# Relation counts on 128 partitions: one full-height product per chunk in place of two of 16 rows

**Profiler page.** One profiled execution on the slowest core, in us unless ns is written; L12 is line 12 of the kernel. 1 busy time (PEld: TensorE's weight loads), 2 busy tenths in 40 slices (PEclk: granted clock), 3 DMA queues, 4 the chain that ended last, 5 costly groups with the idle time before them and its releaser, 6 DMA issues.

```text
span 1187.4 us, 21759 instructions
## 1 busy us (share of the span) xinstructions
PE 1095.2 (92%) x8337; PEld 839.0 (71%) x8337; DVE 705.0 (59%) x2235; ACT 400.2 (34%) x878; POOL 338.2 (28%) x479
## 2 busy tenths in 40 slices
PE   0899999989999996999999999999999998999980
PEld 0466656668888873667888888666767677888960
DVE  7997877964546463521455452264446564877776
ACT  3766665437565511221112211132222222211124
POOL 7421120110000025653111112664565211354210
PEclk9999999999999997999999999999999999999985
DMA  5210010036798614434454543342343221122003
GB/s 185 78 47 19 19 27 19 14 70 189 177 199 193 171 47 149 119 104 123 153 175 160 167 134 107 98 125 85 103 120 109 79 86 50 50 64 68 23 10 110
DMA packets 114246, 119.51 MB, mean 101 GB/s; under 512 B 55016, under 2 KB 92771, under 8 KB 114126
## 3 DMA queue, kind: packets, MB, share of 16 engines
q1 hardware_dynamic: 94844, 77.59, 23.6%
q0 software_dynamic: 12032, 27.45, 8.2%
q10 hardware_dynamic: 7262, 13.04, 3.2%
HBM read 65.31 MB, written 35.50 MB: 85 GB/s over the span
## 4 chain that ended last, share of the span: by engine, by line
PE 77%; DVE 13%; issue 4%; POOL 2%; DMA 1%; ACT 1%; SPq 1%; POOLq 0%; DVEq 0%; ACTq 0%
PE ps L630 22%; PE ps L589 15%; PE ps L1060 9%; PE ps L2399 8%; PE ps L1031 4%; PE ps L1164 3%; PE ps L1166 3%; PE ps L2441 3%; PE ps L1088 2%; PE ps L1190 2%; PE ps L1170 2%; PE ps L1168 2%; PE ps L1073 1%; DMA adj<-in_dst_rows,adj 1%; PE ps L1217 1%
## 5 line engine op out<-in xcount | busy, mean ns | idle before, releaser
L630 PE MATMUL ps<-big,pairB 128*128 128x250 fp8e4 (+1 forms) x2600 | 285.8, 267 | 3.9 <-issue 3.1
L630 PEld LDWEIGHTS ps<-big,pairB 128*128 128x128 f16 x2600 | 246.2, 98 | 34.5 <-issue 4.0
L2399 PE MATMUL ps<-pairA,adj 125*125 125x512 f16 x625 | 188.6, 384 | 0.2 <-ACT adj L2328 0.2
L942 POOL TENSOR_TENSOR st<-st,mhalf 125x1 f32<-125x1 f32 x76 | 49.1, 646 | 335.9 <-DVE st L1695 335.6
L589 PE MATMUL ps<-adj,pairB 125*128 125x250 fp8e4 (+1 forms) x1300 | 140.0, 267 | 1.2 <-DVE pairB L1757 1.2
L589 PEld LDWEIGHTS ps<-adj,pairB 125*128 125x128 f16 x1300 | 122.9, 98 | 17.0 <-DVE pairB L1757 1.5
L2328 ACT ACTIVATE adj<-ps 125x450 fp8e4<-125x450 f32 (+6 forms) x191 | 97.8, 517 | 81.3 <-PE ps L2441 68.6
L1060 PE MATMUL ps<-pairA,adj 125*125 125x512 f16 x450 | 103.0, 387 | 9.2 <-issue 9.1
L2399 PEld LDWEIGHTS ps<-pairA,adj 125*125 125x125 fp8e4 x625 | 79.2, 139 | 38.1 <-issue 1.7
L1060 PEld LDWEIGHTS ps<-pairA,adj 125*125 125x125 fp8e4 x450 | 62.6, 140 | 47.9 <-issue 14.1
L589 PE MATMUL ps<-adj,pairA 125*128 125x250 fp8e4 (+1 forms) x800 | 84.3, 265 | 2.8 <-issue 2.8
(11 more groups left out here) (370 smaller groups left out, 1834.3 us busy)
## 6 DMA issues: line engine op xcount, KB each, us to landing
t_adjTp<-big SPq DMA_DIRECT2D x25, 416.0 KB, 3.7
big<-t_adjTp ACTq DMA_DIRECT2D x25, 416.0 KB
pairB<-xin SPq DMA_DIRECT2D x98, 64.0 KB, 2.0
t_pairs<-pairA SPq DMA_DIRECT2D x50, 112.0 KB
t_xh<-work SPq DMA_DIRECT2D x13, 256.0 KB
pairB<-in_x SPq DMA_DIRECT2D x5, 640.0 KB, 9.8
t_h0p<-pairB SPq DMA_DIRECT2D x5, 640.0 KB
work<-t_xh SPq DMA_DIRECT2D x25, 128.0 KB
```

What stands on the lines that cost most here:

```text
L630: last = pe.matmul(out, half_pair(k, m, b)[:, FEAT * part + 128 * c:FEAT * part + 128 * (c + 1)], slots[:, s:s + n, m, 0:P, b], start=star ...
L942: g.tensor_tensor(st[:, 9:10], st[:, 8:9], k.mhalf[:, 0:1], ALU.pow).then_inc(S[rstd], 1)
L2399: last = pe.matmul(k.ps[0:P, 6 + t % 2, :], k.adj[:, j, PITCH * i:PITCH * i + P], k.pairA[:, j, :], start=(j == 0), stop=(j == TILES - 1))
```

**Starting point.**

- timed runs, median (lowest to highest): 1167.31 us (1166.71 to 1169.24)
- span of the profiled execution: 1187.4 us
- its own time beside the span: the page gives none other than the span
- TensorE busy: 1095.2 us, 92%
- VectorE busy: 705.0 us, 59%
- ScalarE busy: 400.2 us, 34%
- GpSimd busy: 338.2 us, 28%
- mean granted TensorE clock: 0.979

**Reference program.**

```python
msg = h[edge_src] + relvectors[edge_rel]
red = segment_sum(msg, edge_dst, num_segments=n)
return gru_cell(red, h, w_ih, w_hh, b_ih, b_hh)
```

**Modification.**

`CT16` gets all 128 partitions. The constant matrix `same_rel` gets the 16 relations a second time in columns 32 to 47, so that the counting product, unchanged in shape, leaves the counts on partitions 0 to 15 and again on 32 to 47, and zeros elsewhere. ScalarE copies all 128 partitions. The relation vectors are loaded twice (partitions 0 to 15 and 32 to 47). `rel16` has zeros but for the high part on partitions 0 to 15 and the rest on 32 to 47. `relation_sums` then needs one product of 128 rows for each chunk. The in-degree is a product of 128 rows with a column of 0.5.

```diff
+RELS_LOW = 32
-        self.rel = sb("rel", [RELS, FEAT], F32)
-        self.rel16 = self.rel[:, :].bitcast(F16)
+        self.rel_all = sb("rel", [128, FEAT], F32)
+        self.rel, self.rel_again = self.rel_all[0:RELS, :], self.rel_all[RELS_LOW:RELS_LOW + RELS, :]
+        self.rel16 = self.rel_all[:, :].bitcast(F16)[:, 0:FEAT]
-        self.CT16 = self.CT_all[0:RELS, :, :].rearrange(...)
-        self.one16 = sb("one16", [RELS, 1], F16)
+        self.CT16 = self.CT_all[:, :, :].rearrange(...)
+        self.half16 = sb("half16", [128, 1], F16)
@@ relation_sums
-            for part in range(2):
-                pe.matmul(k.ps[0:128, p % 3, ...],
-                          k.rel16[:, FEAT * part + 128 * c:FEAT * part + 128 * (c + 1)], k.CT16[:, tiles[0]:tiles[-1] + 1, :],
-                          start=(part == 0 and (c == 0 or not far)), stop=far, skip_group_check=far)
+            pe.matmul(k.ps[0:128, p % 3, ...],
+                      k.rel16[:, 128 * c:128 * (c + 1)], k.CT16[:, tiles[0]:tiles[-1] + 1, :],
+                      start=(c == 0 or not far), stop=far, skip_group_check=far)
@@ late_products
-            dve.wait_ge(built["rel_in"], 16)
-            rel = prod[0:RELS, 0:FEAT]
-            own.link(v.tensor_scalar(rel, k.rel[:, :], UP / CNT, None, ALU.mult))
-            own.link(v.tensor_copy(k.rel16[:, 0:FEAT], rel))
-            v.tensor_tensor(k.rel16[:, FEAT:2 * FEAT], rel, k.rel16[:, 0:FEAT], ALU.subtract).then_inc(W["prepared"], 1)
+            dve.wait_ge(built["rel_in"], 32)
+            low = slice(RELS_LOW, RELS_LOW + RELS)
+            high, again, rounded = prod[0:RELS, 0:FEAT], prod[low, 0:FEAT], prod[low, FEAT:2 * FEAT].bitcast(F16)[:, 0:FEAT]
+            v.tensor_scalar(high, k.rel, UP / CNT, None, ALU.mult)
+            own.link(v.tensor_scalar(again, k.rel_again, UP / CNT, None, ALU.mult))
+            v.tensor_copy(rounded, again)
+            own.link(v.memset(k.rel_all[:, 0:FEAT // 2].bitcast(U32), 0))
+            v.tensor_copy(k.rel16[0:RELS, :], high)
+            v.tensor_tensor(k.rel16[low, :], again, rounded, ALU.subtract).then_inc(W["prepared"], 1)
@@ build: sync, gpsimd, vector
-        sp.dma_start(k.rel[:, :], d["relv"][:, :]).then_inc(rel_in, 16)
+        sp.dma_start(k.rel, d["relv"][:, :]).then_inc(rel_in, 16)
+        sp.dma_start(k.rel_again, d["relv"][:, :]).then_inc(rel_in, 16)
-        g.memset(k.one16[:, :], 1.0)
+        g.memset(k.half16[:, :], 0.5)
-        v.tensor_scalar(k.same_rel, k.iota_lo, eighth, None, ALU.is_equal)
+        own.link(v.tensor_scalar(k.same_rel, k.iota_lo, eighth, None, ALU.is_equal))
+        v.tensor_scalar(k.same_rel[:, RELS_LOW:RELS_LOW + RELS], k.iota_lo[:, 0:RELS], eighth, None, ALU.is_equal)
@@ build: counts, in_degree
-            s.copy(k.CT16[:, ORDER[t], :], k.ps[0:RELS, 5, ...]).then_inc(ct_out, 1)
+            s.copy(k.CT16[:, ORDER[t], :], k.ps[:, 5, ...]).then_inc(ct_out, 1)
-            return pe.matmul(k.ps[0:P, 5, ...], k.CT16[:, ORDER[t], :], k.one16[:, :],
+            return pe.matmul(k.ps[0:P, 5, ...], k.CT16[:, ORDER[t], :], k.half16[:, :],
```

More of the change, by code:

```diff
@@ L362, in __init__ @@
         self.CT = self.CT_all[0:RELS, :, :]
-        self.CT16 = self.CT_all[0:RELS, :, :].rearrange("r t c -> r (t c)").bitcast(F16)[:, 0:TILES * P].rearrange("r (t c) -> r t c", c=P)
-        self.one16 = sb("one16", [RELS, 1], F16)
+        self.CT16 = self.CT_all[:, :, :].rearrange("r t c -> r (t c)").bitcast(F16)[:, 0:TILES * P].rearrange("r (t c) -> r t c", c=P)
+        self.half16 = sb("half16", [128, 1], F16)
         self.indeg = sb("indeg", [P, 32], F32)
@@ L1119, in relation_sums @@
                 pe.wait_ge(G["copied"], p - 2)
-            for part in range(2):
-                pe.matmul(k.ps[0:128, p % 3, 2 * P * c:2 * P * c + len(tiles) * P].rearrange("f (t p) -> f t p", p=P),
-                          k.rel16[:, FEAT * part + 128 * c:FEAT * part + 128 * (c + 1)], k.CT16[:, tiles[0]:tiles[-1] + 1, :],
-                          start=(part == 0 and (c == 0 or not far)), stop=far, skip_group_check=far)
+            pe.matmul(k.ps[0:128, p % 3, 2 * P * c:2 * P * c + len(tiles) * P].rearrange("f (t p) -> f t p", p=P),
+                      k.rel16[:, 128 * c:128 * (c + 1)], k.CT16[:, tiles[0]:tiles[-1] + 1, :],
+                      start=(c == 0 or not far), stop=far, skip_group_check=far)
         def gru(p, c, j0, j1):
@@ L1987, in sync @@
         sp.wait_ge(small_in, 48)
-        sp.wait_ge(rel_in, 16)
+        sp.wait_ge(rel_in, 32)
         for t, i in enumerate(ORDER[0:BUILD_MOVES]):
@@ L2332, in counts @@
             act.wait_ge(deg_in, TOLD[(STOP[t] - 1) // BULK])
-            s.copy(k.CT16[:, ORDER[t], :], k.ps[0:RELS, 5, CT_ROOM * (t % 2):CT_ROOM * (t % 2) + P]).then_inc(ct_out, 1)
+            s.copy(k.CT16[:, ORDER[t], :], k.ps[:, 5, CT_ROOM * (t % 2):CT_ROOM * (t % 2) + P]).then_inc(ct_out, 1)
         def degree(t):
@@ L2405, in in_degree @@
             pe.wait_ge(ct_out, t + 1)
-            return pe.matmul(k.ps[0:P, 5, 2 * CT_ROOM + t % 2:2 * CT_ROOM + t % 2 + 1], k.CT16[:, ORDER[t], :], k.one16[:, :],
+            return pe.matmul(k.ps[0:P, 5, 2 * CT_ROOM + t % 2:2 * CT_ROOM + t % 2 + 1], k.CT16[:, ORDER[t], :], k.half16[:, :],
                              start=False, stop=True, skip_group_check=True)
```

**Outcome.** The edit saved 0.85% of the run time.

The changed kernel takes 1158.47 us (median of 4 runs, 1155.54 to 1159.25) against 1167.88 us before (median of 4, 1166.71 to 1169.24). The medians differ by 9.4 us; the ratio of the runs is 0.9915, 95% interval 0.990 to 0.993, which is 9.9 us. Measured twice more, the ratio came to 0.9919 (0.9904 to 0.9934) and 0.9921 (0.9906 to 0.9935). The forecast was 1158.3 us, 9.0 less than before.

The account below looks back on a forecast made before the run. TensorE was taken to set the pace. Savings of 6.5 us (relational layer) + 2.5 (build) + 0 (added work) = 9.0 us off 1167.3 gave 1158.3 us, range 1154.5 to 1165.5 for 8 in 10.

Parts of the forecast that it names:

- The bound: Whole kernel and relational layer: TensorE, busy 92% of the span, sets the pace; VectorE waits 66.0 us for gate products.
- the first visit: First relation sum, at 714.3 us: its 0.30 us saving is absorbed by TensorE's wait for ScalarE's copy, 0.7 us.
- The price of a relation sum: Relational layer: two 16-row products cost 0.40 us a visit, 0.09 lost on each way; one step of 0.108 stays.
- dense visit: Relation sum of a dense group in the relational layer, 250 columns, two matmuls: saves 0.30 us each, 14 such visits.
- The rival that only the products go: Relation sums and in-degree: edge losses stay, only fewer matmuls count, 2.6 us saved, 1164.7 us; chance 14%.
- Term one: Relation sums of the relational layer: full height and one product in place of two save 6.5 us.
- Term two: In-degree products of the build: 0.21 us saved each, counted for 12 of 25, 2.5 us in all.
- What is added: New VectorE operations, second vector load, larger copies: priced at nothing because covered by waits; 2.6 us if all uncovered.
- The time of the profile: Whole kernel: the 9.0 us off the profiled span of 1187.4 is carried unchanged to the timed median, 1167.3.
- The rule: Trainium skill on TensorE weight loads: row count doesn't matter, so 16 rows would have no price of their own.
- The rival of waits: Relational layer and build: time saved is spent in waits, layer gives nothing, build 1 us, 1166.3 us; chance 9%.
- The slower rival: Relational layer: a halved-clock stretch of 14 us costs 7 us; with two, 5.0 us slower, 1172.3 us; chance 6%.

Follow-up runs that it names:

- the layer alone: The changed kernel, but the in-degree products of the build keep 16 rows; 1160.92 us, ratio to before 0.9946.
- the build alone: The changed kernel, but the relation sums are two products of 16 rows again and only the in-degree has full height; 1165.21 us, ratio 0.9976.

**Why the prediction was right.**

- **The bound.** TensorE sets the pace of the layer, as read from the earlier trace rows: its steps saved came through one to one, but for the first visit.
- **The price of a relation sum.** 0.30 us for a dense visit, 0.41 for a gathered one, 0.26 for one of the last group. The timeline of after shows each of the losses gone. The rival that only the products go is refuted by three runs: full height with as many products keeps 3.8 of the layer's 6.6 us, more passages without more products cost 4.1 us (3.45 in the trace of the layer), one product of 48 rows in place of two brings 2.1 us.
- **Term one, 6.5 us.** 6.57 between the two kernels that have the layer changed and not. The first visit's 0.30 was absorbed: TensorE waits before L1033 0.73 us in the profile after, where it was 0.42.
- **Term two, 2.5 us.** The sum was right (2.8 us by the ratio, 3.0 in the traces at the start of mean2), its parts were not, and that the sum came out is partly luck. I counted the 17 products between 90 and 225 us, let VectorE take back five of them at the end of that stretch, and gave the others nothing. The kernels with and without the build's part, the layer alone and the build alone, show something else. From the third product (68 us) on, each adds 0.2 us to the distance between the two, those ahead of 90 us as well. Between the sixth and the seventh, at 91 to 99 us, TensorE waits longer for VectorE's masking when it comes there earlier, 1.1 us in place of 0.4, and 0.7 us are taken back, at the start of the stretch (without the build's part, then with it):

```profile
PE ps L2456 <- DVE wih L2220: 0.4, 1, 0.4
```

```profile
PE ps L2454 <- DVE wih L2218: 1.1, 1, 1.1
```

After that VectorE takes back nothing: the distance grows by 0.22 us at each product up to the 23rd, at 225 us, is 3.7 us there, and stays. The last two products add nothing, as foreseen. Of the 3.7 some 0.6 were lost behind the build, at a seam that the sum didn't have. The gain that I left out ahead of 90 us and the loss that I left out at the seam go against each other.
- **What is added.** On VectorE the comparison takes 0.34 us at the start and moves what follows by 0.27, ahead of its wait for gathered rows. That wait is 1.12 and 0.70 us in the two profiles of before, 0.58 and 0.69 in the first two after; it covers the comparison, but varies too much between profiles to measure it. In `late_products` the six operations take 1.9 us where three took 1.0, and no wait of TensorE is longer by it. ScalarE's copies of the counts take 263 ns in place of 238, within the 0.03 us that were the bound; GpSimd's constant takes 104 ns in place of 91. The kernel with the layer alone has all of this added work and starts mean2 at 425.36 us, the kernel before at 425.07: 0.3 us by one profile of each, where nothing was priced.
- **The time of the profile.** I carried the difference over, not the span. The span was 20 us off the timed runs, by what looks like chance of that execution. The 9.0 us as a share of it would have given nearly the same median, but a stage's length taken from it (the layer's 255.3) would have been 5.7 us wrong.
- **The rule.** The Trainium skill, TensorE: Matmul & The Clock Gate, "Step-by-step: what each phase is for", holds of a weight load that the row count doesn't matter. For the load itself the trace nearly agrees: 93 ns with 16 rows, 98 with 128 (medians of L1121 and L1122). What the prediction drew from it, that 16 rows would have no price of their own, doesn't follow in a mixed stream. 96, 125 and 128 rows mix without loss, but a product of 16 or 48 rows between taller ones costs 0.2 us more, as its load and the next one don't run ahead. The rule of the Trainium skill, same page, "The mechanism", that loads overlap with running products only when the row group differs, doesn't hold here, as the load at 713.97 for the product at 714.08 shows. The same section also names a background weight buffer, which the prediction left out, and with which this load would fit.
- **The rival of waits**: the layer gave back the first visit's 0.30 alone; the build gave back 0.7 to VectorE and some 0.6 at the seam, and kept 3.0.
- **The slower rival**, the clock: from 714 to 920 in the profile after the granted clock is 1.00, the full one of the two levels, and so it is from 714 to 960, the stretch that the prediction named.

```profile
714.00:920.00 206.00, 206.00 (x1436) 151.84 (x1434) 103.99 (x302) 51.94 (x105) 121.83 (x164) 1.00 0.37 107
```

**What to carry to other kernels.**

A small matmul in the midst of tall ones is to be priced by the distances from its predecessor and to its successor, not by its columns: here a product of 16 rows and one column cost 0.26 us and now costs 0.06 (0.15 less the 0.09 of the earlier trace rows). Zero rows cost TensorE nothing when they bring it to the height of its neighbours, and stacking two such products into one is then a second, smaller gain. Where a difference of under 2% is to be laid to stages, the kernel before wants a second profile, and a stage that gets shorter is to be followed to the seam behind it.

**What the runs showed of the hardware.**

Heights fall into two classes here. 16 and 48 rows between products of 125 or 128 lose 0.09 to 0.10 us on the way in and as much on the way out; 96, 125 and 128 mix without a measurable loss (steps of 0.11 us). Where between 48 and 96 the border lies wasn't tried. In a stream of one class a weight load starts 0.11 us ahead of its product; where the class changes it starts with its product, and its 0.09 us are lost. Several low products in a row pay once: the four of 16 rows from 756.43 to 756.96 take 0.53 us, where four steps are 0.43, and 0.09 are lost ahead of them. The loss was the same, 0.09 to 0.10, behind 8-bit and behind float32 neighbours, and at the start of a sum and inside it.
